# Windowed attention on one core: the products with V of two slots in one place, and the copies of the turned probabilities shared three to one

## The edit

The product with V of slots n-3 and n-2 is done in odd slots n alone, in front of their scores; even slots have none. One normalising operation on VectorE then covers both slots. Of the four heads' copies of turned probabilities in a slot, ScalarE makes those of heads 0, 1 and 2 and VectorE that of head 3 (with the spread inverse sums behind it); before, each made two. ScalarE's copy of head 1 stands between its first and second exponentials.

```diff
+DVE_COPIES, ACT_COPIES = (1, 3)
+JOIN = 2
+        def joined(n):
+            return n > JOIN and n % JOIN == 1
...
             def copy_even(n, parity, h, keys):
                 act.wait_ge(turned, n * HG + h + 1)
                 if h == 0:
-                    act.wait_ge(pv_done, count(n - 1))
+                    act.wait_ge(pv_done, n // JOIN)
...
             def att_split(b, parity, u_before):
-                act.wait_ge(att_done, (b + 1) * GROUPS)
+                act.wait_ge(att_done, (b + 1) * GROUPS // JOIN)
...
                     exponential(n, parity, 0, keys)
                     if x_in_slot(s, last) is not None:
                         x_split(c, x_in_slot(s, last))
+                    if has_previous:
+                        copy_even(n - 1, 1 - parity, 1, keys_before)
                     exponential(n, parity, 1, keys)
...
-            def normalise(n, parity, g, block_parity):
-                dve.wait_ge(pv_done, n + 1)
-                dve.wait_ge(out_odd, (n + 1) * 2)
-                nc.vector.tensor_tensor(att[:, block_parity, g, :], o_bank[:, g * P:(g + 1) * P],
-                                        probs_t[:, parity, HG * WIN:PT_W], ALU.mult).then_inc(att_done, 1)
+            def normalise(k):
+                b, g = k * JOIN // GROUPS, k * JOIN % GROUPS
+                dve.wait_ge(pv_done, k + 1)
+                dve.wait_ge(out_dve, (k + 1) * JOIN * DVE_COPIES)
+                nc.vector.tensor_tensor(att[:, b % 2, g:g + JOIN, :],
+                                        o_bank[:, g * P:(g + JOIN) * P].rearrange("p (g r) -> p g r", r=P),
+                                        probs_t[:, :, HG * WIN:PT_W], ALU.mult).then_inc(att_done, 1)
...
-                    if not (first and s < 2):
-                        normalise(n - 2, parity, (s - 2) % GROUPS, ((s - 2) // GROUPS) % 2)
+                    if joined(n):
+                        normalise(n // JOIN - 1)
...
                     maximum(n, parity, 1, keys)
-                    if has_previous:
-                        copy_odd(n - 1, 1 - parity, 1, keys_before)
                     maximum(n, parity, 2, keys)
...
             def turn(n, parity, h, keys):
                 pe.wait_ge(exp_done, n * HG + h + 1)
-                if h % 2 == 0:
-                    pe.wait_ge(out_even, n * 2 + h // 2)
+                if h == 1:
+                    pe.wait_ge(out_dve, n)
                 else:
-                    pe.wait_ge(out_odd, n * 2 + h // 2)
+                    pe.wait_ge(out_act, n * ACT_COPIES + (h - 1 if h else 0))
...
-                    if not (first and s < 2):
-                        attend(n - 2, parity, q2, (s - 2) % GROUPS, half2, seen(phase, s - 2))
+                    if joined(n):
+                        for k in range(n - 1 - JOIN, n - 1):
+                            attend(k)
                     score(n, c, q, g, half, phase, keys)
```

More of the change, by code:

```diff
@@ L124, in preln_block_kernel @@
         PT_W = HG * WIN + P
-        probs_t = sb("probs_t", [P, 2, PT_W], F32)
+        probs_t = sb("probs_t", [P, JOIN, PT_W], F32)
         att = sb("att", [P, 2, GROUPS, P], F32)
@@ L197, in preln_block_kernel @@
         turned = sem("turned")
-        out_even = sem("out_even")
-        out_odd = sem("out_odd")
+        out_act = sem("out_act")
+        out_dve = sem("out_dve")
         pv_done = sem("pv_done")
@@ L586, in copy_even @@
                 if h == 0:
-                    act.wait_ge(pv_done, count(n - 1))
-                nc.scalar.copy(probs_t[:, parity, h * WIN + keys[0] * P:h * WIN + keys[1] * P],
-                               t_bank[0][:, keys[0] * P:keys[1] * P]).then_inc(out_even, 1)
+                    act.wait_ge(pv_done, n // JOIN)
+                nc.scalar.copy(probs_t[:, n % JOIN, h * WIN + keys[0] * P:h * WIN + keys[1] * P],
+                               t_bank[h % 2][:, keys[0] * P:keys[1] * P]).then_inc(out_act, 1)
             def exponential(n, parity, h, keys):
@@ L627, in _ @@
             copy_even(last_slot, last_slot % 2, 0, END)
+            copy_even(last_slot, last_slot % 2, 1, END)
             copy_even(last_slot, last_slot % 2, 2, END)
@@ L796, in copy_odd @@
                 dve.wait_ge(turned, n * HG + h + 1)
-                if h == 1:
-                    dve.wait_ge(pv_done, count(n - 1))
+                if h == 3:
+                    dve.wait_ge(pv_done, n // JOIN)
                 lo, hi = keys[0] * P, keys[1] * P
@@ L801, in copy_odd @@
                     hi = WIN + P
-                nc.vector.tensor_copy(probs_t[:, parity, h * WIN + lo:h * WIN + hi], t_bank[1][:, lo:hi]).then_inc(out_odd, 1)
+                nc.vector.tensor_copy(probs_t[:, n % JOIN, h * WIN + lo:h * WIN + hi], t_bank[1][:, lo:hi]).then_inc(out_dve, 1)
             def invert(n, parity):
@@ L877, in _ @@
             last_slot = BLOCKS * GROUPS - 1
-            normalise(last_slot - 1, 0, GROUPS - 2, 1)
             invert(last_slot, 1)
-            copy_odd(last_slot, 1, 1, END)
             copy_odd(last_slot, 1, 3, END)
-            normalise(last_slot, 1, GROUPS - 1, 1)
+            normalise(BLOCKS * GROUPS // JOIN - 1)
             last_unit = UNIT0 + (CHUNKS - 1) * len(FULL) + len(step_units(False, True))
@@ L1086, in turn, with attend @@
                 last.then_inc(turned, 1)
[L1088 to L1093, removed]
+            def attend(n):
+                c, t = divmod(n, SLOTS)
+                q, g, keys = t // GROUPS, t % GROUPS, seen(c % SEQ_CHUNKS, t)
+                slots, _ = window(q, c % 2, keys)
+                pe.wait_ge(out_act, (n + 1) * ACT_COPIES)
+                pe.wait_ge(out_dve, (n + 1) * DVE_COPIES)
+                pe.wait_ge(att_done, n // JOIN)
                 for j, k in slots:
@@ L1097, in attend @@
                         last = nc.tensor.matmul(o_bank[h * DH:(h + 1) * DH, g * P:(g + 1) * P], v[:, k, col:col + DH],
-                                                probs_t[:, parity, h * WIN + j * P:h * WIN + (j + 1) * P],
+                                                probs_t[:, n % JOIN, h * WIN + j * P:h * WIN + (j + 1) * P],
                                                 start=(j == keys[0]), stop=(j == keys[1] - 1), tile_position=(0, h * DH),
                                                 skip_group_check=True)
-                last.then_inc(pv_done, 1)
+                if n % JOIN == JOIN - 1:
+                    last.then_inc(pv_done, 1)
             def begin(kind, i, u, c, q):
@@ L1116, in step @@
                     has_previous = not (first and s == 0)
-                    q2, half2 = ((s - 2) // GROUPS, half) if s > 1 else (CB - 1, 1 - half)
                     keys, keys_before = seen(phase, s), seen(phase, s - 1)
@@ L1129, in step @@
                         i = x_in_slot(s, last_step)
-                        pe.wait_ge(att_done, count(n - 1))
+                        pe.wait_ge(att_done, max((n + JOIN - 1) // JOIN - 1, 0))
                         pe.wait_ge(normed, (c + 1) * CB + i + 1)
@@ L1150, in _ @@
             last_slot = BLOCKS * GROUPS - 1
-            attend(last_slot - 1, 0, CB - 1, GROUPS - 2, 1, END)
+            for k in range(last_slot + 1 - JOIN, last_slot):
+                attend(k)
             for h in range(HG):
                 turn(last_slot, 1, h, END)
-            attend(last_slot, 1, CB - 1, GROUPS - 1, 1, END)
+            attend(last_slot)
             begin("O", 0, UNIT0 + (CHUNKS - 1) * len(FULL) + len(step_units(False, True)), CHUNKS, 0)
```

## The computation

```python
def attention(x):                       # x: [4, 2048, 512], 16 heads of 32
    q, k, v = (heads(x @ w.T + b) for w, b in ((wq, bq), (wk, bk), (wv, bv)))
    scores = einsum('bhqd,bhkd->bhqk', q, k) * 32 ** -0.5
    scores = scores + where(abs(i - j) <= 128, 0, -inf)
    out = einsum('bhqk,bhkd->bhqd', softmax(scores), v)
    return merge(out) @ wo.T + bo

x = x + attention(layernorm(x))
n = layernorm(x)
w_scale, i_scale = mean(abs(wf)), max(abs(n)) / 127
q_weight = sign(wf) * (abs(wf) > 0.5 * w_scale)
x = x + (clip(round(n / i_scale), -128, 127) @ q_weight.T) * w_scale * i_scale + bf
```

## The kernel as it stood

| what | value |
|---|---|
| median of 3 runs | 1666.87 us (1666.32 to 1667.99) |
| the profiled execution's own time | 1670.37 us |
| its span in the profile | 1668.4 us |
| TensorE (PE) busy | 1615.7 us, 97% |
| VectorE (DVE) busy | 1329.6 us, 80% |
| ScalarE (ACT) busy | 1086.6 us, 65% |
| ScalarE copies of turned probabilities (L588) | x512, 238.7 us, 466 ns each |
| VectorE copies of turned probabilities (L802) | x512, 312.2 us, 610 ns each |
| VectorE normalising (L823) | x256, 74.4 us, 290 ns each |
| TensorE clock granted | 1.00 in the stretch from 200 to 1500 us |

### One profiled run, no edit

The page is one execution under the profiler, slowest core; times in us unless marked ns, Lnnn a source line. Parts: engine busy times, 40 slices in busy tenths (PEclk is TensorE's granted clock), DMA queues, the critical chain, the costliest instruction groups (busy, mean ns, idle before and its releaser), DMA issues.

```text
span 1668.4 us, 44998 instructions
## 1 busy us (share of the span) xinstructions
PE 1615.7 (97%) x16440; PEld 1242.8 (74%) x16451; DVE 1329.6 (80%) x4042; ACT 1086.6 (65%) x2945; POOL 290.2 (17%) x476
## 2 busy tenths in 40 slices
PE   7999999999999999999999999999999999987598
PEld 6777787777777788777777778777777777765354
DVE  7688888878788878878787887888788887778587
ACT  3566666666666666666666666666666666666387
POOL 3121121112211111112211111211212111111100
PEclk9999999999999999999999999999999999999799
DMA  5000101010100101010010101011010101011298
GB/s 177 26 28 27 52 15 52 27 51 15 52 27 27 39 28 52 27 39 27 27 52 24 42 27 52 15 38 41 27 52 14 52 27 39 27 39 52 83 376 331
DMA packets 47960, 92.81 MB, mean 56 GB/s; under 512 B 3840, under 2 KB 3840, under 8 KB 47744
## 3 DMA queue, kind: packets, MB, share of 16 engines
q1 hardware_dynamic: 47744, 89.93, 15.7%
HBM read 56.37 MB, written 33.55 MB: 54 GB/s over the span
## 4 chain that ended last, share of the span: by engine, by line
PE 95%; DVE 2%; issue 1%; ACT 1%; DMA 0%; POOL 0%; SPq 0%; POOLq 0%; DVEq 0%; ACTq 0%
PE bank L1080 20%; PE bank L979 15%; PE bank L981 14%; PE bank L980 14%; PE bank L1097 12%; PE bank L1065 11%; PE bank L1180 4%; PE bank L1000 2%; PE bank L1084 2%; PE bank L1170 1%; PE bank L1177 1%; DVE keys_lo L691 1%; ACT probs L595 0%; ACT probs_t L588 0%; DVE probs_t L802 0%
## 5 line engine op out<-in xcount | busy, mean ns | idle before, releaser
L595 ACT ACTIVATE probs<-probs,neg_max 128x384 f32<-128x384 f32 (+1 forms) x1024 | 610.0, 599 | 15.5 <-DVE neg_max L816 14.0
L816 DVE CUSTOM_DVE_ANT_0 probs<-bank,mask 128x384 f32<-128x384 f32 (+1 forms) x1024 | 509.6, 535 | 59.5 <-PE bank L1065 56.5
L588 ACT COPY probs_t<-bank 128x384 f32<-128x384 f32 (+1 forms) x512 | 238.7, 466 | 426.9 <-PE bank L1080 426.4
L1080 PE MATMUL bank<-ident,probs 128*128 128x128 f32 x2944 | 422.9, 278 | 8.1 <-DVE probs_t L802 4.3
L1080 PEld LDWEIGHTS bank<-ident,probs 128*128 128x128 f32 x2944 | 332.9, 141 | 100.9 <-issue 54.5
L802 DVE COPY probs_t<-bank 128x384 f32<-128x384 f32 (+2 forms) x512 | 312.2, 610 | 68.8 <-PE bank L1084 65.7
L514 POOL COPY spread<-inv_sum 128x128 f32<-128x128 f32 x256 | 75.1, 293 | 1152.8 <-DVE inv_sum L806 1138.0
L1097 PE MATMUL bank<-probs_t,v 128*32 128x128 f32 x5888 | 214.1, 277 | 10.8 <-ACT probs_t L588 7.8
L1097 PEld LDWEIGHTS bank<-probs_t,v 128*32 128x32 f32 x5888 | 145.5, 109 | 101.0 <-issue 88.7
L595 ACT ACTIVATION_READ_ACCUMULATOR probs<-probs,neg_max 128x1 f32 x1024 | 194.6, 190 | 0.0
L823 DVE TENSOR_TENSOR att<-bank,probs_t 128x128 f32<-128x128 f32 x256 | 74.4, 290 | 95.9 <-PE bank L1097 89.5
(11 more groups left out here) (119 smaller groups left out, 2592.6 us busy)
## 6 DMA issues: line engine op xcount, KB each, us to landing
x_res<-in_L_attn_x_dram SPq DMA_DIRECT2D x64, 256.0 KB, 2.7
out_dram<-x_res SPq DMA_DIRECT2D x64, 256.0 KB, 2.1
out_dram<-v SPq DMA_DIRECT2D x32, 512.0 KB, 7.3
x_in<-in_L_attn_x_dram SPq DMA_DIRECT2D x15, 1024.0 KB, 5.5
x_early<-out_dram SPq DMA_DIRECT2D x12, 512.0 KB, 6.3
probs<-out_dram SPq DMA_DIRECT2D x12, 512.0 KB, 6.2
x_in<-out_dram SPq DMA_DIRECT2D x8, 512.0 KB, 6.3
x_in<-in_L_attn_x_dram SPq DMA_DIRECT2D x4, 256.0 KB, 3.7
```

What stands on the lines that cost most here:

```text
L588: nc.scalar.copy(probs_t[:, parity, h * WIN + keys[0] * P:h * WIN + keys[1] * P], t_bank[0][:, keys[0] * P:keys[1] * P]).then_inc(out_even, 1)
L595: nc.scalar.activation(probs[:, j, cols], probs[:, j, cols], ACT.Exp, bias=neg_max[:, j:j + 1], scale=-1.0, accum_out=row_sum[:, j:j + 1]) ...
L816: nc.vector.tensor_tensor_reduce(out=probs[:, j, cols], in0=scores[h][:, cols], in1=mask[:, cols], scale=-SCALE, scalar=FAR, op0=ALU.add, ...
L1080: last = nc.tensor.transpose(t_bank[h % 2][:, j * P:(j + 1) * P], probs[:, parity * HG + h, j * P:(j + 1) * P], ident[:, :])
```

## A guess before measuring

TensorE was taken to bound the kernel, its matmuls back to back with few waits. The terms -24 + 21 + 4 + 3 gave about +4 us, so 1670 us, range 1652 to 1685.

## Timing with the edit

The edit cost 1.0% of the run time.

The changed kernel takes 1684.80 us (median of 4 runs, 1683.26 to 1687.35) against 1667.43 us: ratio 1.0105, 95% interval 1.0092 to 1.0119, so 17.4 us slower. The profiled execution took 1683.26 us, its span is 1681.2 us.

What follows compares the result with a forecast made beforehand.

Steps and rivals of the forecast that it cites:

- main cause: Even slots: a Q or K unit's bank must be emptied by ScalarE and VectorE before the next unit begins; 21 us lost.
- 0.27 us lost in five even slots: Slots 0, 8, 10, 12, 14: TensorE ready at 1.68 us, chain needs about 1.95; some 75 to 80 times, 21 us.
- the gain from joining: Even slots go from unit to scores directly; 128 pairs x 0.21 us of switching removed, about 27 us, or 22 us.
- the direct step from a unit to the scores: Even slots: this switch on TensorE somewhat dearer, as in the first slot, so about 22 us gained instead of 27.
- slots 1 and 9: The longer normalising on VectorE stands behind both products and ahead of the unit's rest; perhaps 4 us lost.
- ScalarE's third copy: Now behind ScalarE's first exponential, it comes just in time for the fourth turn; costs 3 us.
- VectorE's lighter load: Less work on VectorE after the change was claimed to buy nothing here.
- bank's wait: Even slots: TensorE waits for the Q or K unit's bank before the next unit; 21 us lost.

## Afterwards

### Why the prediction was right in its main cause, and 15 us short

The prediction was 1670 us, range 1652 to 1685, with slower (0.45) a little likelier than faster (0.38). Measured were 1684.80 us. That is slower, and 0.2 us inside the range; that it still lies inside is luck. The main cause the prediction named is the one the chip shows. Its terms were mis-sized, and one wait on the same chain was not in it.

**The main cause: in even slots nothing covers the emptying of the unit's bank any more.** A Q or K unit leaves its bank through ScalarE and then VectorE, and the next unit may begin about 1.96 us after its last matmul. With a product with V ahead of the scores TensorE came to that point after 2.48 us and mostly waited for nothing; without it TensorE is there after 1.68 us. The prediction put 0.27 us on each such slot, read at the one place in the old trace where a slot had no product, the very first; slots 8, 10 and 14 wait 0.28 us. In sum the five slots 0, 8, 10, 12 and 14 take 1.84 us a chunk more. That is 25.8 us in the 14 middle chunks and some 28 us in all, where 21 us were forecast.

Three runs show the cause. With the joined products alone, the copies left as they were, the kernel took 1680.31 us, with the same waits. When on top of that the next unit had to wait for ScalarE's reading only (VectorE's remainder of Q and K left out), it took 1654.50 us, 25.8 us less; the same edit took only 6.1 us off the old kernel (1661.16 us). So without that wait the joined products are 6.7 us faster than the old kernel with the same edit, and with it they are 13.1 us slower than the old kernel. The third run, with all work kept, is told in the next paragraph.

**What was too small: slots 0 and 12.** The step "0.27 us lost in five even slots" took the chain to start with the unit's end everywhere. In slots 0 and 12 VectorE is late from the slot before. It ends slot 11 with the copy of head 3, the statistics of a finished block and those of x, 2.85 us from 688.73 to 691.58 in the trace, and begins its part 1.89 us after the unit's last matmul in place of 1.16. Slot 12 waited 0.43 us in the old kernel already and 0.93 us now; slot 0 0.15 and 0.65. With VectorE's statistics of x and normalising of x moved from slots 11 and 15 to 10 and 14, all else as changed, the kernel took 1671.03 us, 13.8 us less. In that run the five slots wait about as the forecast had it. That it lies within 1.1 us of the predicted 1670 is partly luck, as the errors of the next two terms work against each other.

**What was too large: the gain from joining.** Forecast were 22 to 27 us, from 0.21 us of switching in a pair: 0.80 us for a product, less 0.59 us for its 24 weight loads. But the span of the loads is not the work. Four small matmuls go together every 0.109 us, six such groups are 0.65 us, and the last group still streams when the last load has ended. So 0.14 us a product is switching, and the trace gives exactly that back: 12.32 us of products a chunk became 11.20, 8 pairs x 0.14, 18 us in all. Nor is the direct step from a unit to the scores dearer, for which 5 us were taken off: it costs as much as that from a unit to the product (0.33 and 0.32 us). A part of the switching can be seen in the old trace. TensorE begins to load the weights of the scores, which use the array in another mode than the product (32*128 for 128*32), only 0.20 us after the product's last load has ended, with its last group of matmuls in between; within a unit the next weights are loaded under the running matmul.

```profile
803.50 0.38 PEld L1097 LDWEIGHTS bank<-probs_t,v 128*32 128x32 f32 x16 [0.36 <-issue]
...
804.07 0.19 PEld L1065 LDWEIGHTS bank<-keys_hi,queries_hi 32*128 32x128 f32 x4 [0.20 <-issue]
```

The Trainium skill, page "TensorEngine Tiling (Array Packing)", section "Key Properties", says that changing the tiling mode drains TensorE. The trace agrees with it, by that gap of 0.20 us.

**What did not come: slots 1 and 9.** Some 4 us were put there for the longer normalising (425 ns for 290) behind both products. The turns there come 0.60 and 0.66 us later too, with the second product, and the next unit begins 3.08 and 3.13 us after the last matmul, no later than in slots where there is no Q or K rest (3.13 us); from turns to unit there is no more than 0.03 us extra.

**ScalarE's third copy** was put at 3 us. The changed kernel is 4.5 us above that with the joined products alone. Of this 0.15 us a chunk, 2.1 us in the 14 middle chunks, is a wait ahead of the fourth turn in slot 2, where the split of x stands before the copy as well. The copies shared anew without the joined products cost 3.6 us (1670.78 us), with the middle chunks as before. That VectorE's lighter load buys nothing held: that kernel was slower, not faster. What the prediction did not see is that this copy also sits on the same chain: when the bank's wait alone was taken out of the changed kernel, only 12.7 us came back (1672.09 us), as the fourth turn then waited for ScalarE's copy of head 1, behind the exponential, the maximum and VectorE's rest.

By terms, in the order gain, bank's wait, slots 1 and 9, third copy: -24 + 21 + 4 + 3, or +4 us, was forecast, and about -18 + 28 + 0.5 + 4.5 = +15 us comes out of the distances and runs, with +17.4 us between the medians. What the missing 2.4 us are is not shown.

### What to carry to other kernels

Work that is gathered in every second slot leaves the other slots short: hold each of them against the time in which the buffers they reuse come free, before the switches saved are counted. Then look at each slot by itself for when the engine that frees the buffer begins, not only at how long it takes; what stands at the end of its slot before (here statistics and normalising of x, which moved one slot earlier gave 13.8 us back) starts the chain late. When a wait on such a chain is taken out, look for a second one from the same engine behind it.

### What the runs showed that was not expected

- One wait of a chain hid another: in the joined kernels, freeing the bank early was worth 12.7 us with ScalarE's copy of head 1 on the chain and 25.8 us without it.
- For a product of four-at-a-time small matmuls the span of the weight loads (0.59 us for 24) understates what it takes (0.65 us), as the last group is not in it.
- The copies' new share, with each slot's product left in its place, cost nothing in the middle chunks (95.23 and 95.24 us). In the last chunk it cost 0.19 us in slots without a unit at full granted clock (5.16 against 4.97 us); three other slots there took 4.3 us more together, with a granted clock of 0.71 to 0.74 against 1.00.
